# A grouped-attention layer on eight cores: three of four q parts as split fp32r passes, rests on GpSimd, a second copy of Wo by casting DMA

**Profiler page.** One profiled execution on the slowest core, in us unless ns is written; L12 is line 12 of the kernel. 1 busy time (PEld: TensorE's weight loads), 2 busy tenths in 40 slices (PEclk: granted clock), 3 DMA queues, 4 the chain that ended last, 5 costly groups with the idle time before them and its releaser, 6 DMA issues.

```text
span 153.2 us, 2597 instructions; the slowest of 8 cores (151.9 to 153.2 us)
## 1 busy us (share of the span) xinstructions
PE 146.7 (96%) x724; PEld 108.3 (71%) x724; DVE 102.3 (67%) x322; ACT 98.0 (64%) x344; POOL 81.1 (53%) x82
## 2 busy tenths in 40 slices
PE   7999898999799999999999999999999999999993
PEld 7753343748568957867886787688778987776971
DVE  2448861557696597869859954993699588256832
ACT  3163422456956997697699669677967797764130
POOL 3004300342764877878578694667666667476100
DMA  4799998078991299079439809602500430000001
GB/s 126 173 304 337 328 344 281 5 175 237 304 332 56 34 351 287 17 257 270 163 94 320 275 2 276 276 0 47 231 0 0 141 137 0 0 0 2 4 0 68
DMA packets 5102, 23.96 MB, mean 156 GB/s; under 512 B 576, under 2 KB 960, under 8 KB 3040
## 3 DMA queue, kind: packets, MB, share of 16 engines
q1 hardware_dynamic: 4752, 23.33, 48.5%
q10 hardware_dynamic: 336, 0.46, 1.1%
HBM read 23.53 MB, written 0.26 MB: 155 GB/s over the span
## 4 chain that ended last, share of the span: by engine, by line
PE 78%; DMA 12%; DVE 4%; SPq 1%; ACT 1%; issue 1%; DVEq 0%
PE bank L329 16%; PE bank L314 15%; DMA wq_raw<-wq_dram 7%; DMA effT<-fwT_dram 6%; PE bank L431 5%; PE bank L470 5%; PE bank L466 5%; PE bank L397 4%; PE bank L350 4%; PE bank L352 4%; PE bank L456 3%; PE bank L264 3%; PE bank L511 2%; PE bank L379 2%; PE bank L404 2%; PE bank L271 1%
## 5 line engine op out<-in xcount | busy, mean ns | idle before, releaser
L989 POOL TENSOR_TENSOR wo_lo<-wo_raw,wo_hi 128x512 fp32r<-128x512 f32 x32 | 40.5, 1276 | 12.0 <-ACT wo_hi L535 11.8
L314 PE MATMUL bank<-wq_raw,xT 128*128 128x512 f32 x64 | 30.4, 597 | 1.0 <-DMA wq_raw<-wq_dram 0.8
L329 PE MATMUL bank<-wkv_raw,xT 128*128 128x256 f32 x128 | 30.1, 379 | 0.0
L329 PEld LDWEIGHTS bank<-wkv_raw,xT 128*128 128x128 f32 x128 | 23.5, 190 | 3.6 <-issue 1.0
L967 POOL TENSOR_TENSOR rc_q<-rc_q,rs_q 128x512 f32<-128x512 f32 x8 | 12.9, 1608 | 14.1 <-DVE rs_q L794 14.1
L535 ACT ACTIVATE wo_hi<-wo_raw 128x512 fp32r<-128x512 f32 x32 | 20.2, 639 | 0.0
L876 DVE CUSTOM_DVE_ANT_0 sc<-bank,cst 128x128 f32<-128x128 f32 x32 | 7.5, 287 | 17.6 <-PE bank L397 17.6
L314 PEld LDWEIGHTS bank<-wq_raw,xT 128*128 128x128 f32 x64 | 10.9, 190 | 9.9 <-issue 9.2
L671 ACT ACTIVATE sc<-sc,scmin 128x128 f32<-128x128 f32 x32 | 12.5, 402 | 1.7 <-DVE scmin L876 1.7
L350 PE MATMUL bank<-wo_hi,o_r 128*128 128x512 f32 x28 | 13.5, 483 | 0.0
L583 ACT ACTIVATE es_q<-bank,nmax_q 128x128 f32<-128x128 f32 x32 | 11.3, 370 | 3.5 <-DVE rs_q L794 3.5
(11 more groups left out here) (126 smaller groups left out, 324.8 us busy)
## 6 DMA issues: line engine op xcount, KB each, us to landing
wq_raw<-wq_dram SPq DMA_DIRECT2D x8, 1024.0 KB, 10.0
wo_raw<-wo_dram SPq DMA_DIRECT2D x8, 1024.0 KB, 6.2
wkv_raw<-wkv_dram SPq DMA_DIRECT2D x8, 512.0 KB, 7.7
effT<-fwT_dram SPq DMA_DIRECT2D x4, 256.0 KB, 7.5
cst<-consts_dram SPq DMA_DIRECT2D x1, 512.0 KB, 13.3
x<-xs_dram SPq DMA_DIRECT2D x1, 256.0 KB, 4.2
x<-xs_dram ACTq DMA_DIRECT2D x1, 256.0 KB, 7.6
mT<-mag_dram SPq DMA_DIRECT2D x1, 256.0 KB, 8.9
```

What stands on the lines that cost most here:

```text
L314: mm = pe.matmul(q_bank[:, :], xT[:, k, OWN, :], wq_raw[u % QBUF][:, k, :], start=first, stop=last)
L329: mm = pe.matmul(kv_made_in[:, t, :, :], xT[:, k, t, :], wkv_raw[u % KVBUF][:, k, :], start=k == 0, stop=k == KT - 1)
L989: pool.tensor_tensor(wo_lo[g % OBUF][:, h, :], wo_raw[g % 2][:, h, :], wo_hi[g % OBUF][:, h, :].bitcast(F32), ALU.subtract).then_inc(wo_lo ...
```

**Timings so far.**

- time, median of 3 runs: 154.79 us (154.75 to 158.09)
- the profiled execution, its own time: 155.0 us
- its span on the slowest core: 153.2 us (cores 151.9 to 153.2)
- PE matmul busy: 146.7 us (96%)
- VectorE, ScalarE, GpSimd busy: 102.3, 98.0, 81.1 us (67%, 64%, 53%)
- granted PE clock, mean: 0.999 to 1.000 on every core
- PE busy in 0:25, 25:50, 50:75, 75:100, 100:125, 125:153 us: 22.8, 24.0, 25.0, 25.0, 25.0, 24.9 us
- DMA, HBM read: 23.5 MB, 155 GB/s over the span
- chain that ended last: PE 78%, DMA 12%, VectorE 4%, ScalarE 1%

**Reference program.**

```python
x = x + 0.5 * ffn(layernorm(x))        # ffn: (x @ W.T + lora) / column_norm * magnitude
x = x + attn(layernorm(x))
x = x + 0.5 * ffn(layernorm(x))
...
q, k, v = h @ Wq, h @ Wk, h @ Wv       # 32 q heads, 8 k and v heads of 128, h is 256 x 512
qs, ks_ = softmax(q), softmax(k)
gs = log_sigmoid(k) / 16
o_lin = gla_scan(qs, ks_, v, gs)       # gated linear attention
y = sliding_window_attn(rope(q), rope(k), v)
o = (0.5 * y + 0.5 * o_lin).astype(bfloat16).astype(float32) @ Wo
```

**Modification.** In units 1 and 3 to 7, three of the four q parts are computed from rounded high and low parts of both operands: hi*hi, hi*lo and lo*hi, each an fp32r pass, in place of one fp32 matmul. ScalarE rounds Wq, GpSimd subtracts. Wo is read twice from memory: once as it is, once by a DMA that GpSimd issues and that writes fp32r. ScalarE, no longer GpSimd, widens the output tile. From unit 1 on, q's exponentials stay in PSUM, and VectorE scales them out of it; q's bank is free only after that. The effective weight is scaled and summed on GpSimd ahead of the units instead of on VectorE within them. In the prologue, the identity rides with x, the squares of the weight are added up before a single matmul, the own tile's second norm is turned in two halves, and the matmul that put x into the output bank is gone; x is added by VectorE at the end. The first GpSimd scaling by 0.5 is folded into a logarithm's scale. The lora matrices share a buffer with the third k and v load, and the q load of a unit stands ahead of its k and v load.

```diff
+NATIVE_Q = (0, 2)
+SPLIT_K = 3
+WARM_UP = 11
...
+            sp.wait_ge(lora_made, KT)
             load_wkv(2)
-            for g in range(KVH):
+            for g in range(KVH + 1):
+                if g + 2 < KVH:
+                    load_wq(g + 2)
+                if g >= 2:
+                    load_wo(g - 1)
                 if g + KVBUF < KVH:
                     load_wkv(g + KVBUF)
-                if g + 2 < KVH:
-                    load_wq(g + 2)
-                if g + 1 < KVH:
-                    load_wo(g + 1)
             for half in range(2):
...
             for k in range(KT):
                 if k == KT // 2:
-                    pe.wait_ge(ident_in, 16)
+                    pe.wait_ge(x_in[OWN], 16)
                     turn_norm(0, OWN)
                 pe.matmul(lora_bank[k][:, :], lora_sb[:, 0, k * P:(k + 1) * P], lora_sb[:, 1, :], start=True, stop=True)\
                   .then_inc(lora_made, 1)
             ffn(0, OWN, (0, 1, 2))
-            sum_squares(0)
-            sum_squares(1)
+            turn_norm(0, PAST)
+            sum_squares()
...
                 else:
 
                     pe.wait_ge(q_rotated, u)
                     pe.wait_ge(q_exp, u)
+                    if u >= 2:
+                        pe.wait_ge(q_scaled, u - 1)
                 pe.wait_ge(wq_in[u % QBUF], 16 * (u // QBUF + 1))
                 for k in parts:
                     first, last = k == 0, k == KT - 1
-                    mm = pe.matmul(q_bank[:, :], xT[:, k, OWN, :], wq_raw[u % QBUF][:, k, :], start=first, stop=last)
-                if last:
-                    mm.then_inc(q_made, 1)
+                    if u in NATIVE_Q or k >= SPLIT_K:
+                        mm = pe.matmul(q_bank[:, :], xT[:, k, OWN, :], wq_raw[u % QBUF][:, k, :], start=first, stop=last)
+                        continue
+                    pe.wait_ge(xT_lo_made, 1)
+                    pe.wait_ge(wq_lo_made, splits_before(u) * SPLIT_K + k + 1)
+                    pe.matmul(q_bank[:, :], xT_hi[:, k, :], wq_hi[:, k, :], start=first, stop=False)
+                    pe.matmul(q_bank[:, :], xT_hi[:, k, :], wq_lo[:, k, :], start=False, stop=False)
+                    mm = pe.matmul(q_bank[:, :], xT_lo[:, k, :], wq_hi[:, k, :], start=False, stop=last)
+                mm.then_inc(q_made if last else q_front_made, 1)
...
+            def round_wq(g, parts):
+
+                if g in NATIVE_Q or g >= KVH:
+                    return
+                act.wait_ge(wq_in[g % QBUF], 16 * (g // QBUF + 1))
+                for k in parts:
+                    if g > 1:
+                        act.wait_ge(q_front_made if k < KT // 2 else q_made, g)
+                    act.activation(wq_hi[:, k, :], wq_raw[g % QBUF][:, k, :], ACT.Copy).then_inc(wq_hi_made, 1)
+
+            def widen_o(u, heads=slice(0, GRP), part=0):
+
+                act.wait_ge(o_copied, u + 1 + part)
+                if u >= OBUF:
+                    act.wait_ge(out_made, u - OBUF + 1)
...
                 if not last:
                     exp_q(u + 1)
-                    split_wo(u, 0)
-                if not last:
                     copy_kv(u + 1)
-                else:
-                    split_wo(u, 0)
-                split_wo(u, 1)
...
-                    split_wo(u, 2)
+                    round_wq(u + 3, (0, 1))
                     bend_gates(u + 1)
                 act.wait_ge(state_made, u + 1)
                 act.wait_ge(gates_made, u + 1)
...
-                if not last:
+                    round_wq(u + 3, range(2, SPLIT_K))
                     soften(u + 1)
 
-            for half in HEAD_HALVES:
+            for part, half in enumerate(HEAD_HALVES):
                 copy_o(UNITS - 1, half)
...
+
+            def scale_q(u):
+
+                dve.wait_ge(q_recip, u + 1)
                 if u >= 2:
-                    dve.wait_ge(q_scaled, u - 1)
-                dve.reciprocal(erec_q[u % 2][:, :], esum_q[u % 2][:, :]).then_inc(q_recip, 1)
+                    dve.wait_ge(qs_turned, u - 1)
+                dve.tensor_tensor(es_q[u % 2][:, :, :], q_in(), erec_q[u % 2][:, :].unsqueeze(2).to_broadcast([P, GRP, D]),
+                                  ALU.mult).then_inc(q_scaled, 1)
...
             for u in range(UNITS):
                 last = u == UNITS - 1
-                if 1 <= u <= KT:
-
-                    dve.wait_ge(ffn_made, 2)
-                    dve.tensor_tensor(effT[:, u - 1, :], effT[:, u - 1, :], colscale[:, :], ALU.mult)\
-                       .then_inc(eff_scaled, 1)
-                if KT < u < UNITS - 1:
-                    for a in ((1,), (2, 3))[u - KT - 1]:
-                        dve.wait_ge(eff_scaled, KT)
-                        if a > 1:
-                            dve.wait_ge(eff_summed, a - 1)
-                        dve.tensor_tensor(colscale[:, :], effT[:, 0, :] if a == 1 else colscale[:, :], effT[:, a, :],
-                                          ALU.add).then_inc(eff_summed, 1)
-
                 copy_kr(u)
                 if u == 0:
                     rotate_q(1)
+                if not last:
+                    invert_q(u + 1)
+                    scale_q(u + 1)
                 dve.wait_ge(scored, u + 1)
                 dve.nop(nofuse=True)
...
+            def load_wo_hi(g):
+                if g >= OBUF:
+                    pool.wait_ge(out_made, g - OBUF + 1)
+                pool.dma_start(wo_hi[g % OBUF][:, :, :], wo[g]).then_inc(wo_hi_in[g % OBUF], 16)
+
             def split_wo(g, h):
-                pool.wait_ge(wo_hi_made, g * GRP + h + 1)
+                pool.wait_ge(wo_in[g % 2], 16 * (g // 2 + 1))
+                pool.wait_ge(wo_hi_in[g % OBUF], 16 * (g // OBUF + 1))
+                if g >= OBUF:
+                    pool.wait_ge(out_made, g - OBUF + 1)
                 pool.tensor_tensor(wo_lo[g % OBUF][:, h, :], wo_raw[g % 2][:, h, :], wo_hi[g % OBUF][:, h, :].bitcast(F32),
                                    ALU.subtract).then_inc(wo_lo_made, 1)
 
-            def widen_o(u, heads=slice(0, GRP), part=0):
-
-                pool.wait_ge(o_copied, u + 1 + part)
-                if u >= OBUF:
-                    pool.wait_ge(out_made, u - OBUF + 1)
-                pool.tensor_copy(o_r[u % OBUF][:, heads, :], o_bf[:, heads, :]).then_inc(o_ready, 1)
-
-            pool.wait_ge(mag_halved, 1)
+            def rest_wq(g, k):
+
+                if g in NATIVE_Q or g >= KVH:
+                    return
+                pool.wait_ge(wq_hi_made, splits_before(g) * SPLIT_K + k + 1)
+                pool.tensor_tensor(wq_lo[:, k, :], wq_raw[g % QBUF][:, k, :], wq_hi[:, k, :].bitcast(F32),
+                                   ALU.subtract).then_inc(wq_lo_made, 1)
...
+            scale_eff(3)
+            for k in range(SPLIT_K):
+                rest_wq(1, k)
             rope_q(0)
             rope_k(0)
             scale_q(0)
             scale_k(0)
+            sum_eff()
             for u in range(UNITS):
                 last = u == UNITS - 1
+                if u >= 1:
+                    split_wo(u - 1, 2)
+                    split_wo(u - 1, 3)
                 if not last:
                     rope_q(u + 1)
-                if u >= 1:
-                    widen_o(u - 1)
+                    rope_k(u + 1)
+                rest_wq(u + 3, 0)
+                rest_wq(u + 3, 1)
+                if not last:
+                    scale_k(u + 1)
+                rest_wq(u + 3, 2)
+                if not last:
+                    load_wo_hi(u + 1)
                 split_wo(u, 0)
                 split_wo(u, 1)
-                if not last:
-                    rope_k(u + 1)
```

More of the change, by code:

```diff
@@ L37 @@
 PAST, OWN = 0, 1
-C_ID, C_COS = 0, P
+C_COS = 0
 C_SIN = C_COS + HALVES * D
@@ L68, with layer_program @@
 OBUF = LAG + 1
-WARM_UP = 13
-def layer_program(nc, xs, wq, wkv, wo, fwT, lora, mag, consts, out):
+NATIVE_Q = (0, 2)
+SPLIT_K = 3
+WARM_UP = 11
+def layer_program(nc, x_past, x_own, wq, wkv, wo, fwT, lora, mag, consts, out):
     ctx = ExitStack()
@@ L100, in layer_program @@
         wq_raw = [sb(f"wq_raw{i}", [P, KT, QW]) for i in range(QBUF)]
+        wq_hi = sb("wq_hi", [P, SPLIT_K, QW], F32R)
+        wq_lo = sb("wq_lo", [P, SPLIT_K, QW], F32R)
+        xT_hi = sb("xT_hi", [P, SPLIT_K, P], F32R)
+        xT_lo = sb("xT_lo", [P, SPLIT_K, P], F32R)
         wkv_raw = [sb(f"wkv_raw{i}", [P, KT, 2 * D]) for i in range(KVBUF)]
@@ L147, in layer_program @@
         lin = cst[:, C_LIN:C_ALL].rearrange("p (n k) -> p n k", k=P)
-        ident = cst[:, C_ID:C_COS]
+        x = x_ident[:, 0:HALVES * HID].rearrange("p (t c) -> p t c", t=HALVES)
+        ident = x_ident[:, HALVES * HID:]
         bank = [ctx.enter_context(nc.psum_tensor(f"bank{i}", [P, 512], F32)) for i in range(8)]
@@ L163, in layer_program @@
         x_in, wq_in, wkv_in, wo_in = sems("x_in"), sems("wq_in", QBUF), sems("wkv_in", KVBUF), sems("wo_in")
[L164 to L168, removed]
```

(146 more changed lines are left out.)

65 lines of the change are left out of this document (31 added, 34 removed).

**Outcome.** Slower: a run takes 2.0% more time than it did.

The changed kernel is slower: the ratio to the kernel before is 1.020 (interval 1.012 to 1.028), with 157.4 to 158.4 us in the runs compared, where the kernel before took 154.75 to 158.1 in four runs. The forecast was 151.9 us, with a range of 149.0 to 155.6.

What follows compares the result with a forecast made beforehand. It took the units to be bound by the PE, without idle time between 50 and 125 us. From 154.8 us it took 5.7 off (3.0, about 1.9, 0.8) and added 2.8 (2.3, 0.5): 151.9 us, range 149.0 to 155.6.

Steps and rivals of the forecast that it cites:

- the new wait: Units: q's bank is free only after VectorE's scaling, delaying mask, qg and kg; 0.4 to 0.5 us in five units, 2.3 us.
- The fp32r passes: Units' q: three passes take 0.69 us against 0.86 for an fp32 part, saving 0.17 on 18 parts, 3.0 us.
- the earlier load of unit 2's q: Unit 2: its q load no longer queues behind a k and v load; 0.8 us saved.
- the shorter sums: Prologue: one of two square-summing matmuls goes, half of 2.14 us, and VectorE's additions shorten; part of about 1.9 us.
- the dropped matmul: Prologue: the matmul of x goes; part of the saving of about 1.9 us.
- the earlier first q: Prologue: the first q comes earlier; part of the saving of about 1.9 us.
- the first split: First split: its rests on GpSimd stand before rope; 0.5 us lost.
- The other side: Every unit: GpSimd's three more subtractions or Wo's double read come late, 1 us each, 159 us; slower overall had 0.13.

Runs made afterwards that it cites:

- two denser variants: Changed kernel with GpSimd's effective-weight scaling after the second norm (ratio 1.127); that plus q scaled by GpSimd in SBUF and the first casting load later (ratio 1.092).
- the paused one: Changed kernel with q scaled by GpSimd, norm first, casting load later, and PE waiting for GpSimd's first effective-weight part; 153.7 to 155.0 us without low pairs, ratio 0.994.
- four other variants on a third chip: Changed kernel with one edit each: q scaled late by VectorE (157.56), no splitting (159.5, 160.8), PE's idle stretch filled (158.13), first casting load later (156.58 us).
- the three-part kernel: Changed kernel with q scaled by GpSimd in SBUF, effective weight scaled after the second norm, first casting load later; 168.7 to 169.3 us, ratio 1.092.

**Why the prediction was wrong.**

It forecast 151.9 us, faster, where 157.4 to 158.4 were measured, slower by 2.0%. By the spans of the slowest cores the kernel lost 2.7 us where it was to gain 2.9, so 5.6 us are to be accounted for. On that core 2.7 of them are the prologue, 1.5 the new wait, 1.1 gains in the iterations that came smaller, and 0.3 the end, whose cause was not tested. Step by step:

**The main cause, met by every core, is a wait that was sized too small.** VectorE now scales q out of PSUM in front of the mask, behind ScalarE's last exponential, and q's bank is free only then. The forecast had this wait, with the right chain, and put it at 0.4 to 0.5 us in each of five units, 2.3 us. It cost 3.8 us: the iterations of the changed kernel are 14.02, 13.73, 13.73, 14.95, 14.20, 14.22 and 11.94 us, and with q scaled by GpSimd in SBUF and all splitting kept they are 13.05, 12.88, 12.88, 14.08, 14.09, 14.09 and 11.90. With VectorE's scaling moved behind mask, qg and kg, the first six are 13.06, 12.88, 12.88 and three of 14.09 as well. The forecast spread the wait evenly. In iterations 0 to 3 it is 0.85 to 0.97 each, because the PE there has little else to do between the exponentials and kg; in 4 and 5, where the next k and v projection stands ahead of the turn of rotated q and gives ScalarE 1.73 us more, it is 0.1, and the chain there is the PE alone. The forecast had read unit 3 only, where in the kernel before kg was done 0.63 us before the PE took it (81.54 and 82.17 us); in iteration 1 it was 0.17 us (55.46 and 55.63). In time: with that part and the first casting load moved, 153.17 us, and the changed kernel on the same chip 157.08, one run of each, where the kernel before took 154.5 to 156.3.

**The fp32r passes pay nearly as forecast where the PE binds.** Three of four q parts were to save 0.17 us each, 0.51 in a unit: iterations 3 to 5 fell from 14.56 to 14.09 us, 0.47, with the scaling out of the way. In iterations 1 and 2 only 0.16 came (13.04 to 12.88), as the first half of q fills a wait for kg. All iterations together gave 2.7 us on the slowest core, with the earlier load of unit 2's q among it, where 3.0 and 0.8 were forecast. Without any fp32r pass for q, iterations 4 and 5 took 0.54 us more.

**The prologue was the step that failed outright.** The forecast took 1.9 us off for the shorter sums, the dropped matmul and the earlier first q, and put 0.5 us back for the first split; unit 0 began 1.28 us later on the slowest core, and at best 0.5 to 1.2 us sooner. Three things stood in the way, none of them in the forecast. GpSimd's multiplications of the effective weight ran beside VectorE's half norms, which took 2.47 us against 0.73 when GpSimd waited for them. The PE's idle stretch that this made was followed by a granted clock of 0.50 on four of eight cores, which made eight q matmuls 1.6 us longer; with the stretch filled by small matmuls no clock fell there. And a casting load of 1 MB delayed unit 1's Wq, for which ScalarE waited 1.6 and 1.9 us on two cores; issued later, it delayed none. The slowest core had all three. From the matmul that sums the squares to unit 0's turn it took 24.91 us; a core with the slow norms alone took 21.88, one with the low clock besides 23.2, one with the late Wq besides 23.52. With the norm first and the casting load later, cores at full clock took 20.18 and began unit 0 at 33.0 to 33.8 us, some 2.3 us sooner than the kernel before. The slow norms thus cost every core 1.7 us, and the three together cost the slowest 4.7. So the saving was there, and what failed was the assumption that nothing else in the prologue would be hindered.

That the norm waits for GpSimd agrees with the Trainium skill, "SBUF — State Buffer", section "SBUF: two separate sides": it says that VectorE and GpSimd share one pair of ports, which an operation of GpSimd that comes first keeps for its whole instruction against one of VectorE in a two-port mode or with two inputs in SBUF. By that rule each half waits out one GpSimd multiplication, 1.27 us here, and the two take about 2.5; measured were 2.47.

**The other side.** The forecast's strongest way to a slower kernel, GpSimd's rests or the doubled reads coming late in every unit, didn't happen. Without any splitting, iterations 1 and 2 were longer, 13.89 us against 13.73, and the PE and ScalarE waited for no load but the one in the prologue. Slower it became by the wait that had been seen and sized too small, and by the prologue.

**What to carry to other kernels.**

When an operation moves to another engine, follow the whole chain behind it through the stage with the least filler; here 0.9 us in front of a mask was paid in each iteration that had nothing to put there, and 0.1 where it had. Don't let GpSimd work in SBUF while VectorE has a critical operation with its inputs in SBUF; out of PSUM VectorE was not slowed, its scaling of q taking 0.69 us beside four subtractions of GpSimd in a row. The granted clock differs between cores and between runs of one kernel: before taking a gain from the trace of one core, look at the granted clock of all of them.

**What the runs showed that was not expected.**

- A VectorE multiplication of 128x512 in SBUF took 0.67 us with GpSimd nearly idle, 1.32 in most iterations beside its subtractions, and 6.82 beside five operations in a row. A kernel with q scaled there, off the critical path, lost 3 to 5 us by it in one iteration.
- The granted clock fell to 0.81 for pairs of cores (0 and 1, 2 and 3, 4 and 5, 6 and 7) from about 25 us on, mostly to the end, and iterations of 12.88 us became 14.83. It met the changed kernel in 1 of 5 and 4 of 5 runs, two denser variants in 10 of 10, the variant with only the q scaling and the casting load moved in 4 of 5, the paused one in 5 of 11, four other variants on a third chip in none of 8, and the kernel before in none of 28 on the three chips. (In one of these, of 160.9 us, all four cores of a die had a mean of 0.94.) The Trainium skill, "TensorE: Matmul & The Clock Gate", Part 1, "The HAM clock gate", tells of a peak-current limit of 13/16, which is 0.81, for a whole die; here it came by pairs, and on one die (cores 0 to 3) two cores had a mean of 0.84 and two of 1.00. In the traces no pair in which a core had first fallen to 0.50 in the prologue went to 0.81, but not every pair without that fall did (in the three-part kernel two of four). What makes it strike a given pair stays open, and so does how much of the changed kernel's time on a given chip is decided by it rather than by the two losses above.
